# Feed-forward pieces, gates and output projection in another order, and half of the rotary product on GpSimd

### What does this kernel compute?

```python
h = shift_token(x)                                # second half of the features from the token before
q, k, v = split(h @ wqkv)                         # 8 heads of 64
q, k = l2norm(q) * qs, l2norm(k) * ksc
q = q * cos * scale + rotate_half(q) * sin * scale
k = k * cos / scale + rotate_half(k) * sin / scale
o = local_attention(q, k, v)                      # window of 64 and the window before it
x = x + o @ wo
h = layernorm(shift_token(x)) * lg + lb
a, g = split(h @ w1 + b1)                         # 341 hidden features each, padded to 3 * 128
x = x + (a * gelu(g)) @ w2 + b2
```

### Which lines change?

The last two hidden products go to the banks PROJ and not to a ring. For the units with a tail, the projection of pair c = 3 is not issued ahead in c = 1 but in c = 2, behind the scores, and waits for all three gates; the gates stand together at the end of c = 1. The output projection is in two halves, around norm and attend; the centring stands behind the projection. In the late steps attend comes before norm. The table of the Gelu function is loaded by hand ahead of it. GpSimd, not VectorE, multiplies the swapped halves by the sine table. The new semaphore's name is left out here.

```diff
@@
+GELU = "gelu_and_others"
@@ -711,6 +712,11 @@
             if count > 0:
                 eng.wait_ge(signal, count)
 
+        def ahead(n):
+
+            u, c = divmod(n, CH)
+            return n % PAIRS + 2 < PAIRS and c != CH - 2 and not (u % UNITS and c == 1)
+
         class Transformer:
 
 
...
@@ -748,8 +754,8 @@
                     if tail and c == 0:
                         yield "mean", u - 1, 0
                     if tail and c == 1:
-                        for i in range(3):
-                            yield "hid", u - 1, i
+                        yield "hid", u - 1, 0
+                        yield "hid", u - 1, 1
                     if tail and c == 2:
                         yield "out", u - 1, 0
                     if more:
@@ -758,8 +764,8 @@
                 u = last // CH
                 for kind in ("wo", "mean"):
                     yield kind, u, 0
-                for i in range(3):
-                    yield "hid", u, i
+                yield "hid", u, 0
+                yield "hid", u, 1
                 yield "out", u, 0
 
             def used(self, kind, i, j):
@@ -767,14 +773,16 @@
                 return {"v": (self.v_copied, 2 * i + j + 1), "o": (self.o_done, 2 * i + 2), "turn": (self.oT_done, i + 1),
                         "wo": (self.wo_added, i + 1), "mean": (self.y_done, 2 * i + 1), 
                         "out": (self.out_added, i + 1),
-                        "hid": ((self.gelu_done, HC * i + 2), (self.u_done, HC * i + 1), (self.u_done, HC * i + 3))[j]}[kind]
+                        "hid": ((self.gelu_done, HC * i + 2), (self.u_done, HC * i + 1))[j % 2]}[kind]
 
             def at(self, *piece):
                 return self.RINGS[self.place[piece] % 2]
 
             def hid_at(self, u, part, j):
 
-                return self.at("hid", u, 1 if j == 2 else 2 * part) + (part if j == 2 else j)
+                if j == 2:
+                    return self.at("hid", u, 1) + part
+                return self.PROJ + j if part else self.at("hid", u, 0) + j
 
             def layer(self, u):
                 return u % UNITS // NG
@@ -793,7 +801,7 @@
 
                 def swap(n):
                     sp.wait_ge(self.xs_done, n + 1)
-                    need(sp, self.rot_done, 3 * n - 1)
+                    need(sp, self.turned_done, n)
                     for b in range(2):
                         for h in range(2):
                             to, of = h * DH + b * 32, h * DH + (1 - b) * 32
@@ -814,10 +822,11 @@
                 swap(first + 1)
                 for n in range(first, last + 1):
                     u, c = divmod(n, CH)
+                    if c == CH - 1 and n < last or u % UNITS and c == CH - 2:
+                        swap(n + 1)
                     if c == CH - 1 and n < last:
-                        swap(n + 1)
                         shift_values(u + 1)
-                    if n + 2 <= last and c != CH - 2:
+                    if ahead(n):
                         swap(n + 2)
 
             def pool(self, p, k):
@@ -836,6 +845,13 @@
                             t = rotl[1][:, kind, j, :]
                             p.tensor_scalar(t, t, wl[:, 1, WL_V + V_QK + 2 * kind + j:WL_V + V_QK + 2 * kind + j + 1], None,
                                             ALU.mult).then_inc(tables_ready, 1)
+                p.wait_ge(tables_ready, 12)
+                for n in range(k * PAIRS, (k + 1) * PAIRS):
+                    l, g = self.layer(n // CH), n // CH % NG
+                    p.wait_ge(self.swapped, 64 * (n + 1))
+                    need(p, self.rot_done, 2 * n)
+                    p.tensor_tensor(ab[:, 1, :, :], xw[:, :, :], rotl[l][:, 1, :, g * GW:(g + 1) * GW], ALU.mult)\
+                        .then_inc(self.turned_done, 1)
 
             def pe(self, pe, k):
                 order = list(self.place)
@@ -859,7 +875,9 @@
                 def project(n):
                     u, c = divmod(n, CH)
                     pe.wait_ge(self.shifted, 2 * u + 2)
-                    need(pe, self.rot_done, 3 * n - 2)
+                    need(pe, self.rot_done, 2 * n - 1)
+                    if c == 3:
+                        need(pe, self.u_done, HC * u if u % UNITS else 0)
                     for j in range(2):
                         w = WL_QKV + (j * CH + c) * P
                         mm = pe.matmul(bank[self.PROJ + j], wl[:, self.layer(u), w:w + P],
@@ -920,13 +938,14 @@
                                           ident[:, :])
                     mm.then_inc(self.turn_ready, 1)
 
-                def outer(u):
-                    b = take("wo", u, 0)
-                    for c in range(CH):
+                def outer(u, half):
+                    b = self.at("wo", u, 0) if half else take("wo", u, 0)
+                    for c in (2 * half, 2 * half + 1):
                         pe.wait_ge(self.oT_done, CH * u + c + 1)
                         mm = pe.matmul(bank[b], wl[:, self.layer(u), WL_O + c * P:WL_O + (c + 1) * P], oT[:, u % 2, c, :],
-                                       start=c == 0, stop=c == CH - 1)
-                    mm.then_inc(self.wo_ready, 1)
+                                       start=c == 0, stop=c == CH - 1, skip_group_check=True)
+                    if half:
+                        mm.then_inc(self.wo_ready, 1)
 
                 def centre(u):
                     pe.wait_ge(self.f_shifted, 2 * u + 2)
@@ -938,7 +957,11 @@
                     pe.matmul(bank[self.at("mean", u, 0) + 1], meanw[:, :], sqf[:, :], start=True, stop=True).then_inc(self.var_ready, 1)
 
                 def hidden(u, i):
-                    b = take("hid", u, i)
+                    if i == 2:
+                        b = self.PROJ
+                        pe.wait_ge(self.rot_done, 2 * min(CH * u + CH + 2, (k + 1) * PAIRS - 1) + 1)
+                    else:
+                        b = take("hid", u, i)
                     pe.wait_ge(self.y_done, 2 * u + 2)
                     for x, (part, j) in enumerate((((0, 0), (0, 1)), ((0, 2), (1, 2)), ((1, 0), (1, 1)))[i]):
                         w = WL_1 + ((1 - part) * HC + j) * P
@@ -967,18 +990,23 @@
                     u, c = divmod(n, CH)
                     tail, more = u % UNITS > 0, c == CH - 1 and n < last
                     scores(n)
+                    late = more or tail and c == CH - 2
                     if tail and c == 0:
-                        outer(u - 1)
+                        outer(u - 1, 0)
                     if tail and c == 1:
                         variance(u - 1)
+                    if late:
+                        project(n + 1)
                     if more:
-                        project(n + 1)
                         values(u + 1, 0)
+                    if late:
+                        attend(n)
                     if n < last:
                         norm(n + 1)
-                    attend(n)
+                    if not late:
+                        attend(n)
                     if tail and c == 0:
-                        centre(u - 1)
+                        outer(u - 1, 1)
                     if tail and c == 1:
                         for i in range(3):
                             hidden(u - 1, i)
@@ -986,11 +1014,14 @@
                         out_(u - 1)
                     if more:
                         values(u + 1, 1)
-                    if n + 2 <= last and c != CH - 2:
+                    if ahead(n):
                         project(n + 2)
+                    if tail and c == 0:
+                        centre(u - 1)
                     turn(n)
                 u = last // CH
-                outer(u)
+                outer(u, 0)
+                outer(u, 1)
                 centre(u)
                 variance(u)
                 for i in range(3):
@@ -1047,6 +1078,7 @@
                     a.activation(sqf[:, :], sqf[:, :], ACT.Exp, scale=-0.5).then_inc(self.rstd_ready, 1)
 
                 def gelus(u):
+                    a.preload_act_table_set(GELU)
                     for j in range(HC):
                         a.wait_ge(self.hid_ready, 3 * u + (1 if j < 2 else 2))
                         a.activation(gl[:, j, :], bank[self.hid_at(u, 0, j)], ACT.Gelu,
@@ -1066,19 +1098,20 @@
                     exps(n)
                     if tail and c == 1:
                         inverse_deviation(u - 1)
+                    if more or tail and c == CH - 2:
+                        evacuate(n + 1)
                     if more:
-                        evacuate(n + 1)
                         values(u + 1, 0)
                     if n < last:
                         inverse_norm(n + 1)
-                    if tail and c == 0:
-                        square_centred(u - 1)
                     if more:
                         values(u + 1, 1)
                     if tail and c == 1:
                         gelus(u - 1)
-                    if n + 2 <= last and c != CH - 2:
+                    if ahead(n):
```

(39 more changed lines are left out.)

### Where does the old version spend its time?

One profiled execution on the slowest core, in us unless ns is written; L12 is line 12 of the kernel. 1 busy time (PEld: TensorE's weight loads), 2 busy tenths in 40 slices (PEclk: granted clock), 3 DMA queues, 4 the chain that ended last, 5 costly groups with the idle time before them and its releaser, 6 DMA issues.

```text
span 1240.2 us, 14640 instructions; the slowest of 8 cores (1209.5 to 1240.2 us)
## 1 busy us (share of the span) xinstructions
PE 992.4 (80%) x5653; PEld 470.2 (38%) x5653; DVE 609.7 (49%) x901; ACT 551.9 (45%) x745; POOL 125.8 (10%) x101
## 2 busy tenths in 40 slices
PE   5779766879797668787979663889999987599996
PEld 2435423434343233333434321112222222278885
DVE  2569635444454232544545424844788841633441
ACT  2423134455454224555546332033676775244452
POOL 1147840000000030000000011000000001300000
PEclk9889978889898889899989887555999999889999
DMA  7000042312130001331303014700000000300000
GB/s 238 30 1 1 1 117 58 69 35 65 34 86 18 10 4 25 82 69 35 82 17 86 18 44 103 105 10 1 1 1 1 1 1 29 88 2 1 1 1 8
DMA packets 19607, 48.96 MB, mean 39 GB/s; under 512 B 5209, under 2 KB 11793, under 8 KB 17681
## 3 DMA queue, kind: packets, MB, share of 16 engines
q1 hardware_dynamic: 19538, 48.01, 16.2%
HBM read 21.46 MB, written 1.72 MB: 19 GB/s over the span
## 4 chain that ended last, share of the span: by engine, by line
PE 56%; DVE 17%; DMA 7%; ACT 7%; issue 6%; SPq 4%; POOL 3%; POOLq 0%; DVEq 0%; ACTq 0%
PE ps L1819 6%; PE ps L1852 5%; PE ps L1391 4%; PE ps L1415 4%; PE ps L1839 4%; PE ps L945 4%; DMA xw<-xs 3%; PE ps L952 3%; PE ps L887 2%; DVE ab L1112 2%; DVE ra_mx L1979 2%; PE ps L865 2%; SPq L800 2%; PE ps L927 2%; PE ps L399 2%
## 5 line engine op out<-in xcount | busy, mean ns | idle before, releaser
L1979 DVE TENSOR_REDUCE ra_mx<-ps 128x1 f32<-128x512 f32 x256 | 163.4, 686 | 74.4 <-PE ps L1819 74.4
L1924 ACT ACTIVATE ra_pt<-ps 128x1024 f32<-128x1024 f32 x128 | 130.1, 1023 | 95.2 <-PE ps L1839 94.1
L1819 PE MATMUL ps<-ra_ks,ra_qs 72*128 72x512 bf16 x256 | 115.3, 464 | 29.1 <-DMA ra_ks<-parts 22.2
L1839 PE MATMUL ps<-ra_qs,ra_ks 73*128 73x512 bf16 x256 | 85.7, 423 | 5.8 <-DMA ra_qs<-ra_mt 5.3
L1819 PEld LDWEIGHTS ps<-ra_ks,ra_qs 72*128 72x128 bf16 x256 | 25.8, 101 | 148.7 <-DVE ra_mx L1979 95.9
L1852 PE MATMUL ps<-ra_pt,ra_vc 128*32 128x512 f32 x512 | 76.9, 676 | 6.4 <-ACT ra_pt L1924 6.4
L874 PE MATMUL ps<-sq,headw 64*64 64x512 f32 x256 | 65.4, 629 | 20.3 <-ACT pt L1031 18.4
L1104 DVE TENSOR_TENSOR ab<-ps,rot 128x1024 f32<-128x1024 f32 x32 | 39.2, 1224 | 80.5 <-ACT sq L1018 60.0
L945 PE MATMUL ps<-xcf,wl 128*128 128x512 f32 x96 | 58.5, 762 | 17.8 <-DVE otok L1132 12.1
L865 PE MATMUL ps<-hA,wl 128*128 128x512 f32 x128 | 62.3, 609 | 6.3 <-DVE nT L202 3.2
L1024 ACT ACTIVATE ps<-ps,cols 128x1024 f32<-128x1024 f32 x32 | 34.8, 1088 | 70.0 <-PE ps L874 70.0
(11 more groups left out here) (264 smaller groups left out, 1757.9 us busy)
## 6 DMA issues: line engine op xcount, KB each, us to landing
xw<-xs SPq DMA_DIRECT2D x128, 128.0 KB, 2.3
vs<-va SPq DMA_DIRECT2D x8, 520.0 KB, 4.6
rot<-in_rot SPq DMA_DIRECT2D x2, 2048.0 KB, 15.7
wl<-in_wl SPq DMA_DIRECT2D x2, 1606.5 KB, 15.0
vs<-va SPq DMA_DIRECT2D x8, 390.0 KB, 5.9
ra_qs<-parts SPq DMA_DIRECT2D x12, 192.0 KB
parts<-ra_pc SPq DMA_DIRECT2D x6, 256.0 KB, 2.1
cm_w<-in_cm_w SPq DMA_DIRECT2D x1, 1536.0 KB, 6.7
```

The costliest lines, as they stand in the source:

```text
L1819: pe.matmul(bank[place], self.qs[0:self.TERMS, u, h, q0:q0 + P], self.ks[0:self.TERMS, u, h, a * GW:(a + 1) * GW], start=True, stop=True)\
L1839: mm = pe.matmul(bank[h], self.ks[0:self.TERMS + 1, u, h, j * P:(j + 1) * P], self.qs[0:self.TERMS + 1, u, h, half * GW:(half + 1) * GW], ...
L1924: a.activation(self.pt[:, e % 4, :, :], ps[:, 2 * pair:2 * pair + 2, :], ACT.Exp, scale=float(RD) ** -0.5)\
L1979: v.tensor_reduce(self.mx2[:, z % 2, k:k + 1], bank[self.row_bank(r)[0]], AX_X, ALU.max).then_inc(self.max_done, 1)
```

### How long did it take before?

| | before |
|---|---|
| time, median of 3 runs | 1229.1 us |
| the profiled execution's own time | 1241.96 us |
| its span, slowest core | 1240.2 us |
| TensorE (PE) busy | 992.4 us, 80% |
| VectorE (DVE) busy | 609.7 us, 49% |
| ScalarE (ACT) busy | 551.9 us, 45% |
| GpSimd (POOL) busy | 125.8 us, 10% |
| chain that ended last: PE, DVE, DMA, ACT | 56%, 17%, 7%, 7% |
| mean granted TensorE clock, by core | 0.886 to 0.915 |

### What was predicted before the run?

Steps between the four head pairs' score products set the time: some 4.5 us net in six full tail units (27), plus 1 in each of two closing tails, less 2 at unit changes, taken as 25: 1204 us, range 1192 to 1222.

### Did it help?

The kernel now needs 1.9% more time.

The kernel became slower, not faster: 1259.06 us, median of four runs (1248.67 to 1278.8), against 1229.37 us; the ratio is 1.0193, 95% interval 1.0137 to 1.025. A second set of runs, beside new ones of the kernel before, gave 1243.82 against 1234.9 us, ratio 1.0100 (1.0064 to 1.0135). So the loss is 1 to 2%, and 1204 us was far off.

The account below looks back on a forecast made before the run.

Parts of the forecast that it names:

- the price of GpSimd: Product of the swapped halves on GpSimd: estimated 2.7 us against 1.22 on VectorE, on the path in third and fourth steps.
- the first step of a tail unit: First step between score products in units carrying the previous unit's feed-forward network, 12.2 us: loses about 0.5 to later centring.
- The second step: Second step between score products in a tail unit, the loose one: from 17.4 to 11.6 to 13 us, gain 4.5 to 5.8.
- The third and fourth steps: Last two steps of a tail unit: third about 14.2 us, gain 0.5, GpSimd's product included; fourth, 13.7 before, loses 0.9.
- the closing tails: The two tails closing the transformer stages: a gain of 1 us in each.
- The named risk: GpSimd and VectorE hinder each other: product 5 to 6 us, twelve late steps lose 4 each, about 1245 us; slower 0.07.

### Why was the prediction wrong?

Forecast was 25 us faster; measured was a ratio of 1.0193, and 1.0100 in a second set of runs. The typical core (median of the eight spans) went from 1222 to 1232 us. Two steps of the forecast failed: it put the price of GpSimd at the starts of the two calls at nothing, and it put the first step of a tail unit at a loss of 0.5 us. A step here is the time from the exponential of one pair of heads to that of the next, as a mean over units and cores.

- **The main cause of the slowdown is the product on GpSimd.** With the new order and the product left on VectorE the median core spans 1220.4 us and the kernel is a little faster than before (0.9965, interval 0.9939 to 0.9991); with the product on GpSimd it spans 1232.2. In the old order the same move alone costs 27.7 us (1223.1 to 1250.8, ratio 1.0212). The forecast had the duration roughly right (2.7 us estimated, 2.35 measured against 1.22), but it left out the starts of the two calls. At the first, GpSimd waits for and scales the second layer's tables, 11.3 us of work, before its first product; the first exponential comes 6.7 us later (190.5 to 197.2), and with the scaling moved behind the first products it came at 192.7 and the median core spanned 7.0 us less. At the second call 2.2 us more are lost. Since the stage ahead of the first call does not end at the same time in every profile, the delay is better counted from VectorE's first rotary multiplication of the call to its first exponential (medians over the cores): 15.3 us instead of 10.6 at the first call (11.3 with the scaling moved), and 11.3 instead of 9.0 at the second. These 7.0 us are most of the typical core's loss of some 10.
- **At the second call nothing is scaled, and the start is still later.** On the core examined, the sum comes 1.1 us later because the product takes longer. TensorE waits 3.67 us instead of 1.95 for the first queries and keys, and its score products then take 1.97 us at a granted clock of 0.51 instead of 1.40 at 0.80.
- The Trainium skill, "GPSIMD Engine Reference", section 4.1, gives GpSimd as about twice as slow as VectorE in elementwise work with two inputs; this case's 2.35 against 1.22 us agrees.
- **The forecast gain went to the first step of each tail unit.** The forecast gave that step a loss of 0.5 us for the later centring; it lost 4.3 (12.5 to 16.8). It counted where the centring stands on TensorE and put at nothing what VectorE does ahead of the centring's input. Before, VectorE added the attention's result while the next pair's swap was under way, 3.8 us after the exponential; after, the addition stands behind the swapped product, the sum, the scaling and the output, and comes 10.5 us after it. In the unit examined the swap is issued behind the unit's transfers of the values and landed 7.1 us after its issue, and TensorE waits 3.4 us for the centring's input. With that addition alone moved ahead again the step fell to 14.6 us and the median core from 1232.2 to 1221.5. With the product back on VectorE the step stayed at 17.0, so the order made it. The 2.1 us left over fit the output projection, which the change cut in two: even early, the addition waits for its second half and comes 6.7 us after the exponential. No run tested that by itself.
- **The second step gained, but half of it by another way than forecast.** Forecast were 4.5 to 5.8 us, from the hidden products' new banks, the gates together and the fourth pair's later projection; measured were 3.8 (17.0 to 13.2). With the new order and the product left on VectorE the step is 15.2: the hidden matmuls still wait 2.0 us for the banks that the attention's output holds, and eight of their instructions still take 5.40 us in the unit examined, at a granted clock of 0.68. With the product off VectorE that output comes earlier, the wait is 0.98 us there, and the eight take 3.70 us at a clock of 1.00. So 1.8 us came with the order and 2.0 with the move that the forecast counted only as a cost.
- **The third and fourth steps came near their forecasts as sums of two parts.** The third was forecast at 14.2 and is 14.3; the fourth was to lose 0.9 and lost 0.1. With the order alone they are 12.8 and 12.9, so the order gained 1.8 and 1.5 us and GpSimd took 1.5 and 1.6 of it back. In sum a tail unit's four steps, forecast to shrink by 4.5 us, went from 58.5 to 58.8. Nor did the closing tails gain the forecast 1 us: from the last exponential to the end of the call they take 29.7 and 29.8 us before and 29.6 in both calls after.
- **The named risk did not come as told.** It was that GpSimd and VectorE hinder each other until the product takes 5 to 6 us. After the change all 32 products on the core examined took 2.34 to 2.36 us. The hindrance was seen from the other side, with GpSimd alone changed: a VectorE copy of 0.42 us took 2.28 under a product, and an instruction of 0.49 us in the layer norm took 1.89 to 2.65 in six of eight instances.
- **The slowest core** adds to the first result and not to the mechanism. In the first set of runs it lay 19.8 us behind the median one, in the second 9.7, and 7 to 8 in the kernel before. In the first profile core 7 had a granted clock of 0.50 through 780 to 870 us, in the rotary attention, where core 4 had 0.73; this stage is not touched by the change, and the profile of the kernel before shows the same, with 0.50 on its slowest core (4) and 0.84 on core 7. Whether the change makes that likelier was not settled.

With both edits together, the addition early and the tables scaled later, the kernel is where it was before (0.9989), so even then the forecast 25 us are not there: the first step is still 14.7 us against 12.5, and the second call starts 4.7 us later than before. The single parts of the new order, such as the hidden products' banks or the split projection, were not run one by one.

### What carries over to other kernels?

When work is moved to an idle engine, read that engine's own program from the top: what stands in it ahead of the first moved instruction is now on the path, as the scaling of tables was here. When statements of an in-order engine are put in another order, look in each step at which transfer the first of them waits for, and what short work that someone else needs now stands behind it. When a change has two parts, run each alone before a gain is put down to one: here half of a gain that was forecast for the order came from the other part. And part the slowest core from the median one before a cause is sought.

### What was not expected of the hardware?

- A VectorE copy of 64x512 with one input in SBUF, 0.42 us in every instance of the kernels before and after on the core examined, took 2.28 us, in the old order with the product on GpSimd, beside a GpSimd product with two SBUF inputs (630.58 to 632.94), and ended 0.28 us after that ended. In the same run six of eight instances of a one-input addition of 128x512 in SBUF, 0.49 us otherwise, took 1.89 to 2.65 us and ended 0.28 to 0.30 us after a product. VectorE instructions with an input in PSUM kept their 0.69 and 0.75 us under a product. The Trainium skill, "SBUF — State Buffer", section "SBUF: two separate sides", tells of a port pair that VectorE and GpSimd hold in turn for whole instructions; these ends agree.
- In the rotary attention, which the change leaves as it was, one core stayed at the lower clock of 1.2 GHz throughout a stretch of 90 us in which another had 0.73 on average. The two lines are from the windows of cores 4 and 7 after the change; the clock is the third figure from the end:

```profile
780.00:870.00 90.00, 72.48 (x277) 17.10 (x277) 64.74 (x109) 31.41 (x35) 0.00 (x0) 0.73 0.34 52
```

```profile
780.00:870.00 90.00, 69.15 (x174) 14.33 (x178) 49.83 (x85) 17.39 (x20) 0.00 (x0) 0.50 0.37 58
```
